# Attention tiles pipelined behind the pair loop, key products on GpSimd, decay rows fetched earlier

### What does this kernel compute?

```python
# x: (64, 64, 256), ctx: (64, 64, 128), pos: (64, 64, 2)
# 1: state-space block, 48 heads of 64 channels, state 128, causal conv of 4 taps
xn = rms(x) * norm_w
z, xc, B, C, dt = split(xn @ in_proj_w.T)
xc = silu(conv4(xc) + conv_b)
dt = softplus(dt + dt_bias)
h_t = exp(-exp(A_log) * dt_t) * h_(t-1) + B_t x_t ;  y_t = C_t h_t + D x_t
s = (rms(y) * inner_norm_w * silu(z)) @ out_proj_w.T
x1 = layernorm(x + (x + s))
# 2: cross attention, 32 heads of 8
q = rope(x1 @ Wq) ;  k, v = split(ctx @ Wkv) ;  k = rope(k)
x2 = layernorm(x1 + softmax(q k.T / sqrt(8)) v @ Wout + bout)
# 3: feed-forward, weights from integers
out = layernorm(x2 + ((silu(x2 @ Wg) * (x2 @ Wu)) @ Wd))
```

### What was edited?

- Behind the loop, tile 0 goes ahead: its residual, statistics, power, query product and rotary products are done before those of the other three tiles, whose variance and power are one group behind it. x1 and the input with bias (xb) are computed on GpSimd per tile instead of on VectorE and in one piece.
- TensorE writes all four score groups of a tile back to back, then transposes the probabilities of the tile before and takes its value products. A tile's queries come shortly before its scores. The last tile's value products stand ahead of the feed-forward's first step. The clock-keeping matmuls (keep_clock) behind the queries are gone, and the mean product stands ahead of the last output projection. Banks are dealt out anew, and ScalarE's order follows TensorE's.
- In the loop, the two neighbour products of the keys' rotary step and the rest of the down weights (rest_down) go from VectorE to GpSimd.
- At the start, the first decay rows for eb are fetched ahead of the second part of sta, and one more wx tile is fetched ahead.

```diff
-        down_banks = (bank[1], bank[4])
+        down_banks, x2_bank, gu_banks = (bank[3], bank[4]), bank[0], (bank[1], bank[2])
...
             load_sta(slice(0, BATCH), "sta_in")
             sp.wait_ge(s["sta_in"], 16 * 4)
-            load_sta(slice(BATCH, PAIRS), "sta_in2")
             sp.wait_ge(s["ec_out"], 16)
             load_eb(0)
+            load_wx(X_RAW + 2)
             load_wo(1)
+            load_sta(slice(BATCH, PAIRS), "sta_in2")
             load_eb(1)
             load_wo(2)
             load_mov(1)
...
-                if k + W_AHEAD + 1 < PAIRS:
-                    load_wx(k + W_AHEAD + 1)
+                if k + W_AHEAD + 2 < PAIRS:
+                    load_wx(k + W_AHEAD + 2)
...
-            pe.wait_ge(s["k_sb"], CT)
-            v_proj(0)
-            pe.wait_ge(s["xt"], PAIRS)
-            v_proj(1)
-            out_proj(PAIRS - 1)
             pe.wait_ge(s["y"], PAIRS)
             pe.wait_ge(s["xw_in"], 16 * 5)
             for kt in range(KT):
                 last = pe.matmul(bank[5][:, 0:D], less_mean[:], wq[:, kt], start=kt == 0, stop=kt == KT - 1)
             last.then_inc(s["p_mean"], 1)
+            out_proj(PAIRS - 1)
...
+            def all_scores(n):
+                for g in range(GROUPS4):
+                    scores(n, g)
+
+            pe.wait_ge(s["k_sb"], CT)
+            v_proj(0)
+            pe.wait_ge(s["xt"], PAIRS)
+            v_proj(1)
+            r1_to_channels(0)
+            v_proj(2)
+            q_product(0)
+            pe.wait_ge(s["ce"], PAIRS)
+            v_proj(3)
+            r1_to_channels(1)
             queries(0)
+            r1_to_channels(2)
+            all_scores(0)
+            q_product(1)
+            r1_to_channels(3)
+            q_product(2)
+            probs_to_keys(0, 0)
+            q_product(3)
+            queries(1)
+            probs_to_keys(0, 1)
+            all_scores(1)
+            queries(2)
+            probs_to_keys(0, 2)
+            probs_to_keys(0, 3)
             for g in range(GROUPS4):
-                scores(0, g)
-            for t in range(1, TILES):
-                queries(t)
-            pe.wait_ge(s["q_sb"], TILES)
-            keep_clock(bank[6], 8)
-            for n in range(1, TILES + 1):
-                for g in range(GROUPS4):
-                    if g == 2 and n == TILES:
-                        pe.wait_ge(s["sub"], GROUPS4 * TILES)
-                        x2_to_channels(0)
-                    if g == 2 and n >= 2:
-                        attn_channels(n - 2)
-                    probs_to_keys(n - 1, g)
-                if n >= 2:
-                    attn_out(n - 2)
-                if n == TILES:
-                    pe.wait_ge(s["w_lo"], 2 * KT)
-                    pe.wait_ge(s["wd_lo"], WD_PIECES)
-                    gate_up(0)
-                for g in range(GROUPS4):
-                    if n < TILES:
-                        scores(n, g)
-                    if g >= 1:
-                        attend(n - 1, g - 1)
-                attend(n - 1, GROUPS4 - 1)
-
+                attend(0, g)
+            for n in range(2, TILES):
+                all_scores(n)
+                if n == 2:
+                    queries(3)
+                probs_to_keys(n - 1, 0)
+                probs_to_keys(n - 1, 1)
+                attn_channels(n - 2)
+                probs_to_keys(n - 1, 2)
+                probs_to_keys(n - 1, 3)
+                attend(n - 1, 0)
+                attend(n - 1, 1)
+                attn_out(n - 2)
+                attend(n - 1, 2)
+                attend(n - 1, 3)
+            n = TILES - 1
+            probs_to_keys(n, 0)
+            probs_to_keys(n, 1)
+            attn_channels(n - 1)
+            x2_to_channels(0)
+            probs_to_keys(n, 2)
+            probs_to_keys(n, 3)
+            attend(n, 0)
+            attend(n, 1)
+            attn_out(n - 1)
+            attend(n, 2)
+            attend(n, 3)
+            pe.wait_ge(s["w_lo"], 2 * KT)
+            pe.wait_ge(s["wd_lo"], WD_PIECES)
+            gate_up(0)
...
             def key_rope(t):
                 dve.wait_ge(s["k_raw"], 2)
-                rope(k_raw[:, t], t, krt, kru, "krope_t", "krope_u", trig)
+                dve.tensor_tensor(krt[:, t], k_raw[:, t].rearrange("p (h a b) -> p h a b", a=4, b=2),
+                                  spread(spread(trig[:, 0, t], 2, 2), 1, X_HEADS), ALU.mult).then_inc(s["krope_t"], 1)
...
-            for t in range(TILES):
+
+            def residual(t):
                 dve.scalar_tensor_tensor(r1[:, t], b_o[t // 2][:, (t % 2) * D:(t % 2 + 1) * D], ry[:, t:t + 1], r1[:, t],
                                          ALU.mult, ALU.add).then_inc(s["r1"], 1)
 
                 dve.wait_ge(s[counter], steps[0])
                 dve.tensor_scalar(r, m[:, :, 1], 1.0, LN_EPS, ALU.mult, ALU.add).then_inc(s[done], 1)
 
-            dve.wait_ge(s["r1"], TILES)
-            variance(r1, st6, mv, rl[:], TILES, "ln", 0, "ln_var")
+            residual(0)
+            dve.wait_ge(s["r1"], 1)
+            variance(r1[:, 0:1], st6[:, 0:1], mv[:, 0:1], rl[:, 0:1], 1, "ln", 0, "ln_var")
+            for t in range(1, TILES):
+                residual(t)
             dve.wait_ge(s["pow"], 3)
-            dve.tensor_tensor(trig_q[:], trig[:], spread(spread(rl[:], 2, 4), 1, 3), ALU.mult).then_inc(s["trig_q"], 1)
-            for t in range(TILES):
-                dve.tensor_scalar(x1[:, t], r1[:, t], mv[:, t, 0:1], rl[:, t:t + 1], ALU.subtract, ALU.mult).then_inc(s["x1"], 1)
-
-
-            dve.wait_ge(s["trig_q"], 1)
-            for t in range(TILES):
+            dve.tensor_scalar(trig_q[:, :, 0], trig[:, :, 0], rl[:, 0:1], None, ALU.mult).then_inc(s["trig_q"], 1)
+
+            def query_rope(t):
+                dve.wait_ge(s["trig_q"], 2 if t else 1)
                 dve.wait_ge(s["p_q"], t + 1)
                 rope(bank[4 + t][:, 0:D], t, qrt, qru, "rope_t", "rope_u", trig_q)
+
+            query_rope(0)
+            rest = slice(1, TILES)
+            dve.wait_ge(s["r1"], TILES)
+            variance(r1[:, rest], st6[:, rest], mv[:, rest], rl[:, rest], TILES - 1, "ln", 2, "ln_var")
...
-                    if g == 1 and n >= 2:
-                        add_input(n - 2)
                     if g >= 1:
                         subtract(g - 1)
-                    if g == 2 and n >= 2:
-                        norm(n - 2)
+                    if g == 1 and n == 0:
+                        dve.wait_ge(s["pow"], 4)
+                        dve.tensor_tensor(trig_q[:, :, rest], trig[:, :, rest], spread(spread(rl[:, rest], 2, 4), 1, 3), ALU.mult
+                                          ).then_inc(s["trig_q"], 1)
+                        query_rope(1)
+                    if g == 2 and n == TILES - 1:
+                        norm(0)
                 subtract(GROUPS4 - 1)
...
-            for n in range(TILES):
+            less_maxima(0)
+            query_rope(2)
+            less_maxima(1)
+            query_rope(3)
+            divide(0)
+            for n in range(2, TILES):
                 less_maxima(n)
-                if n >= 1:
-                    divide(n - 1)
+                add_input(n - 2)
+                divide(n - 1)
+            norm(TILES - 3)
 
...
+            def rest_down(i):
+                pool.wait_ge(s["wd_hi"], i + 1)
+                pool.tensor_tensor(wd_l[:, 2 * i:2 * i + 2], w_d[:, 2 * i:2 * i + 2].bitcast(F32),
+                                  wd_h[:, 2 * i:2 * i + 2].bitcast(F32), ALU.subtract).then_inc(s["wd_lo"], 1)
+
+            def key_partners(t):
+
+                pool.wait_ge(s["k_raw"], 2)
+                pool.wait_ge(s["trig_d"], 11)
+                qk = k_raw[:, t].rearrange("p (h a b) -> p h a b", a=4, b=2)
+                for half, sign in ((0, 2), (1, 1)):
+                    pool.tensor_tensor(kru[:, t, :, :, half], qk[:, :, :, 1 - half], spread(trig[:, sign, t], 1, X_HEADS),
+                                       ALU.mult).then_inc(s["krope_u"], 1)
+
             for k in range(PAIRS):
                 if k + W_AHEAD < PAIRS:
                     rest_wx(k + W_AHEAD)
                 if k + 2 < PAIRS:
                     decay_matrix(k + 2)
+                if k - 2 in WD_AT:
+                    rest_down(WD_AT.index(k - 2))
+                if KEY_AT <= k < KEY_AT + TILES:
+                    key_partners(k - KEY_AT)
...
+            def rope_sum(t):
                 pool.wait_ge(s["rope_t"], t + 1)
                 pool.wait_ge(s["rope_u"], 2 * (t + 1))
                 pool.tensor_tensor(qrt[:, t], qrt[:, t], qru[:, t], ALU.add).then_inc(s["rope"], 1)
+
+            def input_bias(t):
+                pool.tensor_scalar(x1[:, t], r1[:, t], mv[:, t, 0:1], rl[:, t:t + 1], ALU.subtract, ALU.mult).then_inc(s["x1"], 1)
+                pool.wait_ge(s["x1"], t + 1)
+                pool.tensor_tensor(xb[:, t], x1[:, t], bo[:], ALU.add).then_inc(s["xb"], 1)
+
+            rope_sum(0)
```

(105 more changed lines are left out.)

23 lines of the change are left out of this document (5 added, 18 removed).

### What did one profiled run look like?

One profiled execution on the slowest core, in us unless ns is written; L12 is line 12 of the kernel. 1 busy time (PEld: TensorE's weight loads), 2 busy tenths in 40 slices (PEclk: granted clock), 3 DMA queues, 4 the chain that ended last, 5 costly groups with the idle time before them and its releaser, 6 DMA issues.

```text
span 303.6 us, 6107 instructions; the slowest of 8 cores (296.3 to 303.6 us)
## 1 busy us (share of the span) xinstructions
PE 266.3 (88%) x2282; PEld 212.8 (70%) x2282; DVE 216.4 (71%) x381; ACT 159.3 (52%) x288; POOL 166.4 (55%) x157
## 2 busy tenths in 40 slices
PE   0898689979899999999989999799689989899991
PEld 0776556856688768868767788588576766899981
DVE  0689375999889959996998899553875466455463
ACT  2466648634874696478447845223344452724430
POOL 0598924877579839974966599354498000000000
PEclk9999669999999999999999999799979867799997
DMA  5932875555538354341515140000000000000011
GB/s 149 205 97 52 148 153 173 170 124 165 145 71 212 110 158 98 95 137 60 153 56 154 27 138 19 1 3 0 2 0 2 2 0 2 0 2 1 2 36 35
DMA packets 21831, 23.97 MB, mean 79 GB/s; under 512 B 6850, under 2 KB 18886, under 8 KB 21802
## 3 DMA queue, kind: packets, MB, share of 16 engines
q1 hardware_dynamic: 20522, 22.29, 28.4%
q10 hardware_dynamic: 1280, 1.30, 1.7%
HBM read 22.75 MB, written 0.82 MB: 78 GB/s over the span
## 4 chain that ended last, share of the span: by engine, by line
PE 54%; DVE 23%; issue 8%; ACT 6%; DMA 6%; SPq 2%; POOL 1%; POOLq 0%; DVEq 0%; ACTq 0%
PE psum L397 25%; PE psum L499 7%; DVE acc L1077 4%; PE psum L476 4%; PE psum L694 3%; PE psum L705 3%; PE psum L718 2%; DMA ident<-k_ident 2%; PE psum L451 2%; DMA eb<-ec_rows 2%; DVE yz L1127 2%; PE psum L681 2%; DVE y L1119 2%; DVE ce L1113 2%; ACT L922 2%
## 5 line engine op out<-in xcount | busy, mean ns | idle before, releaser
L1077 DVE SCALAR_TENSOR_TENSOR acc<-psum,par,acc 128x504 f32<-128x504 f32 (+2 forms) x72 | 52.7, 732 | 4.2 <-ACT acc L803 2.3
L499 PE MATMUL psum<-wo_raw,yz 128*128 128x256 f32 x192 | 45.3, 379 | 0.0
L397 PE MATMUL psum<-xh,zh 128*128 128x512 f32 x96 | 38.4, 441 | 5.5 <-DVE yz L1127 5.5
L1315 POOL TENSOR_TENSOR wx<-wx_raw,wx 128x256 fp32r<-128x256 f32 x24 | 17.8, 747 | 41.2 <-ACT wx L783 41.1
L499 PEld LDWEIGHTS psum<-wo_raw,yz 128*128 128x128 f32 x192 | 36.2, 189 | 5.6
L1311 POOL TENSOR_TENSOR rl<-rl,mhalf 128x1 f32<-128x1 f32 (+2 forms) x7 | 4.7, 676 | 63.9 <-DVE rl L1175 63.9
L1398 POOL TENSOR_TENSOR ssq<-ssq,sq 128x512 f32<-128x512 f32 x23 | 34.3, 1492 | 9.2 <-ACT sq L878 9.2
L397 PE MATMUL psum<-xh,wx 128*128 128x512 f32 x96 | 36.8, 425 | 1.2 <-DVE acc L1081 1.2
L1331 POOL TENSOR_TENSOR gd<-g_sb,dd 128x512 f32<-128x512 f32 x24 | 34.2, 1427 | 0.5
L1339 POOL TENSOR_TENSOR e_sb<-e_sb,gd 128x512 f32<-128x512 f32 x24 | 32.1, 1336 | 2.7 <-ACT e_sb L795 0.9
L882 ACT ACTIVATE psum<-psum 128x512 f32<-128x512 f32 x24 | 14.0, 582 | 29.1 <-PE psum L397 29.1
(11 more groups left out here) (183 smaller groups left out, 630.6 us busy)
## 6 DMA issues: line engine op xcount, KB each, us to landing
eb<-ec_rows SPq DMA_DIRECT2D x24, 256.0 KB, 4.2
zr_raw<-zr SPq DMA_DIRECT2D x24, 192.0 KB, 3.4
wx_raw<-wx SPq DMA_DIRECT2D x24, 128.0 KB, 3.6
wo_raw<-wo SPq DMA_DIRECT2D x24, 128.0 KB, 2.2
raw_d<-f_wd SPq DMA_DIRECT2D x3, 256.0 KB, 3.3
raw<-f_wg SPq DMA_DIRECT2D x2, 352.0 KB, 3.2
raw<-f_wu SPq DMA_DIRECT2D x2, 352.0 KB, 5.1
out<-xo SPq DMA_DIRECT2D x4, 128.0 KB, 1.8
```

The source lines that it names most:

```text
L397: last = pe.matmul(into, lhs, rhs, start=i == 0, stop=i == len(parts) - 1)
L499: last = pe.matmul(b_o[t // 2][:, t % 2 * D:(t % 2 + 1) * D], yz[:, k % 2, t * P:(t + 1) * P], wo_raw[:, k % O_RAW], start=k == 0 and t % ...
L1077: dve.scalar_tensor_tensor(a3[:, :, j:S], x3[:, :, 0:S - j], par[:, k, TAPS - 1 - j:TAPS - j], a3[:, :, j:S], ALU.mult, ALU.add).then_inc( ...
L1315: pool.tensor_tensor(wx[:, k % X_SPLIT, 1], wx_raw[:, k % X_RAW], wx[:, k % X_SPLIT, 0].bitcast(F32), ALU.subtract).then_inc(s["wx_lo"], 1)
```

### How fast was the old version?

| | |
|---|---|
| time, median of 3 runs | 305.94 us (305.88 to 306.19) |
| the profiled execution's own time | 305.43 us |
| span of its slowest core (core 7) | 303.6 us; the eight cores 296.3 to 303.6 us |
| busy of that span | TensorE 88%, VectorE 71%, GpSimd 55%, ScalarE 52% |
| chain that ended last | TensorE 54%, VectorE 23%, issue 8%, ScalarE 6%, DMA 6%, GpSimd 2% |
| pair loop | until about 204 us |
| residual, norm and queries | about 209 to 221 us |
| attention tiles | about 221 to 268 us |
| granted TensorE clock, share of full speed | 1.00 from 80 to 120 us; 0.50 from 245 to 250 us; 0.52 from 255 to 260 us |

### What did the forecast say?

TensorE was taken to pace the pair loop, then a serial chain, then TensorE and VectorE taking turns, to set the end. Savings of 5 + 6 + 1 + 2.5 = 14.5 us gave 291.5 us, between 285 and 299.5.

### What happened to the run time?

Change in run time: -6.5%.

The kernel takes 286.84 us (median), against 306.06 us before on the same chip: a ratio of 0.9355 (95% interval 0.9294 to 0.9416), about 19 us less. The profiled execution took 284.12 us; its slowest core, core 3, spans 282.3 us, and the eight cores 279.9 to 282.3 us.

What follows compares the result with a forecast made beforehand.

Steps and rivals of the forecast that it cites:

- Tiles: Attention tiles behind the loop: cycle from 10.4 us to near 8.5, 6 us off for three tiles.
- the half clock: TensorE's clock in the attention tiles: it may stay at half, one reason for taking only 6 us off.
- Behind the loop: Serial chain up to the first scores: statistics, residuals, a larger power and x1 leave it, an estimated 5 us off.
- the mean product: In the chain behind the loop: its place lets the sum of squares start about 1.5 us sooner.
- Loop and start: Pair loop and its loads: 1 us from VectorE's wait for eb, 2.5 us from TensorE's wait for the gate.
- the decay rows: In the loop, VectorE's 5.0 us wait for eb covers other TensorE work; 1 us of it counted.
- the gate: In the loop, TensorE waits 5.5 us for it, partly from key products and down rests; 2.5 us come back.
- The last value products: Moved ahead of the feed-forward at no cost by itself, since TensorE does them either way.
- The other side: In the tiles, GpSimd's queue holds everyone and TensorE stays at 1.2 GHz: attention gives back all, 308 us; slower 0.05.
- GpSimd's queue: In the tiles, GpSimd, in order with keys, values, x1 and powers, becomes the queue everyone waits for.

### Why was the prediction right, and which term was too small?

The forecast was 291.5 us (285 to 299.5) for 286.8 us measured, with 306.1 us before: the direction held, and one of its four terms was sized at half of what it gave.

The main cause of the 19 us is the new order of the attention tiles: from the first scores of tile 0 to the end of the kernel it is 84.0 us before and 72.3 us after, 11.7 us less in the mean of the cores, where 6 us were forecast. It takes both of its halves. Scores grouped back to back in the old place left the kernel at 305.95 us, as it was: TensorE was busy 5.6 us less and waited 6.7 us more, because VectorE still got each tile's scores only behind the transposes of the tile before. Scores in the new place, but not grouped, took 295.8 us, 9 us more than the changed kernel, and 82.0 us of the 84.0 stayed. With the old order put back in two rounds alone, the kernel took 298.5 us (one execution).

**Tiles: the term that was mis-sized.** The forecast counted up to 2 us a tile for score groups that run side by side, gave VectorE about 8 us a tile, put the cycle of a tile at 8.5 us for 10.4, and took the half clock to stay ("since the half clock may stay"). The saving by running side by side was right: four groups take 1.3 us for 3.3. The cycle was not. It came to 7.0 us, and VectorE was busy 6.2 us of it.

The half clock did not stay either, and its return was put at nothing. The clock granted to TensorE from tile 0's scores to the feed-forward rose from a mean of 0.69 to 0.80 to one of 0.91 to 1.00. What that is worth was read three ways. In a run with the changes to the loop and the start undone, the same instructions took 40.64 us at a mean of 0.79 on one core and 34.45 us at 1.00 on another, 0.36 us for each of 17.1 us at 1.2 GHz. Two cores of the changed kernel give 0.34 us. Over the eight cores of the kernel before, a straight line gives 0.28 us. The kernel before spent 22.1 us of the stretch at 1.2 GHz in the mean of its cores and the new one 1.7 us. By the lowest and the highest rate the 20.4 us are 5.7 to 7.3 us of the 11.7, an estimate. The rest, 4.4 to 6.0 us, is the order itself, near the 6 us of the forecast. That split stays an estimate, since no run held the old order at full clock throughout. Full-size products added to the old order raised the clock from 0.76 to 0.87 and made the kernel 0.9% slower (1.0037 to 1.015), so what the clock gave back did not pay for the added work.

**Why the clock fell before.** In the kernel before, as in the run with ungrouped scores, value products of 18 columns and score groups of 32 rows follow one another for 3 to 5 us, and the clock falls in or behind them. On one core of the kernel before, TensorE had been busy without a break from 221.3 us when the clock fell between 227 and 228 us; in the run with ungrouped scores the longest idle gap in the 3 us ahead was 0.5 us. The Trainium skill, in TensorE: Matmul & The Clock Gate, section "Why this matters for your kernels", names idle gaps between bursts as what drops the clock in mid-kernel; no long gap came ahead of these falls. A fall behind a pause is on record too: with the old order back in two rounds, TensorE stood still for 2.1 us on one core up to 225.4 us, and the clock fell before 226 us. The new order breaks most of that series up by transposes and the output product, but one piece is left, tile 0's value products and tile 2's scores, 4 to 5 us on end. There or just behind it the clock fell on three of the eight cores of the changed kernel, between 221 and 223 us, and on the other five it stayed at 1.00 through the same instructions. With the same order of the tiles, but tile 0 not ahead, the cores spent 9.7 us at 1.2 GHz. So the new order made the fall rarer and did not rule it out, and what exactly the chip counts is not settled by these runs. That five cores of eight kept the full clock throughout is in part luck.

**Behind the loop: right in size.** Forecast 5 us, measured 5.1 us. Putting residuals, statistics and power of all four tiles together again gave back 2.4 us of it. The rest was not tried by itself. The traces of the slowest cores put 1.7 us ahead of the power of the sum of squares, where the forecast had 1.5 us for the mean product ahead of the last output projection, and 3.4 us behind it, where x1 went to GpSimd.

**Loop and start: right to the 22nd pair, then part of it lost.** Forecast 3.5 us, of which 1 us for the decay rows and 2.5 us for the gate. The 2nd pair's product with the decay matrix came 1.2 us earlier, and between the 4th and the 6th pair, where VectorE no longer makes the key products, 2.8 us more were gained; the 22nd pair came 3.8 us earlier. The last two pairs gave 1.5 us back, and the loop ended 2.3 us earlier. On the slowest core TensorE's one long wait for VectorE's gate, 2.0 us, stands there. With the changes to the loop and the start undone, the last two pairs took 12.6 us again, as before, against 14.1 us, so the loss belongs to this change, but which of its pieces makes it stays open. In the same run four cores took 1.9 us longer in the mean and TensorE's waits for the gate were 3.3 us again on one of them, against 0.3 us on the same core number. VectorE's wait for the decay rows (5.0 us, now 2.8) fell by 2.2 us for about 1 us gained, as the forecast had it: part of it covered TensorE's own work.

**The last value products.** They were called free, and were: 2.05 us moved from behind the feed-forward's first product to ahead of it, and the part behind shrank by 1.8 us.

**The other side did not come.** GpSimd's queue was the feared bottleneck. It is busy 24 us of the 34.5 now, where it was 15 of 44, and TensorE's waits for its rotary sums come to 1.3 us on the slowest core. It was also feared that without the clock-keeping products the clock would stay low; it rose.

### What carries over to other kernels?

Where two engines take turns, look for the place and for the grouping together. Grouping small products alone saved time here that turned into waiting, since the consumer got them no earlier, and the earlier place alone gave 2 us of the 11.7. Before sizing a reorder on TensorE, compare cores of one run that were granted different clocks in the stretch: it tells what a microsecond of half clock costs there, and if the reorder may bring the clock back, that belongs in the sum as a term with a chance. A lighter queue on an engine that only sometimes holds the pace, like VectorE in this loop, gave no more than the waits shown for it. Follow such a gain pair by pair to the end of the loop, since here the last two pairs lost part of it.

### What did the runs show of the hardware that was not expected?

The granted clock of TensorE fell to 1.2 GHz while TensorE was shown busy, behind series of value products (128x18) and score groups (32 rows), and in one kernel on some cores and not on others: in the kernel after, core 1 went to 0.50 from 221 to 227 us at the end of tile 0's value products and tile 2's scores, and core 3 stayed at 1.00 through the same instructions. Four score groups in different row groups take 1.33 us against 1.08 us for one.
